# Expert output bias as one product outside the block loop, 23 blocks per phase, and batch 2 routed ahead of block 0

## The chip, the cores and the metric

The kernel runs on one core of one Trainium2 chip. The metric is the time of one execution on the device, in microseconds (us). An execution has five compute engines that run their own instruction streams and meet at semaphores: TensorE (PE, with its weight loads as PEld), VectorE (DVE), ScalarE (ACT), GpSimd (POOL) and SyncE (SP), which here issues most of the DMA transfers.

## What is computed

Four batches of 512 tokens of width 128 go through two layers. Each layer is a cross attention with a residual, and then a feed-forward part with a residual; that of the second layer is a mixture of experts:

```
probs = softmax(x_flat @ gate_w.T); topk_probs, topk_idx = top_k(probs, 2)
hidden  = relu(x_flat @ w1[e] + b1[e])            # 8 experts, width 512
all_out = hidden @ w2[e] + b2[e]
y = sum over the token's 2 experts of all_out * topk_probs
```

## The kernel before

**Attention.** The rounds r = 0 to 7 (four batches, two layers) have eight steps p each. `round_step` writes down, for all engines at once, the order of their work; each engine walks through the same list and takes its own part. `ends_at(r)` says in which steps the end of the round before is done: the transposed output (`ot`), the output product (`o`, L1241) and the residual (`resid`, L934 on VectorE).

**Routing.** The batch's logits, softmax, choice of two experts (`choose 0` to `choose 3`), a count (`count`, TensorE) and places (`place`) are worked out in small VectorE operations. GpSimd then scatters each token's row twice to a table in HBM that is sorted by expert (L658, eight indirect DMAs a batch). A row also holds the token's weight for each expert and the row to which its result goes. Two batches make a phase. `block_table` (parts 0 to 3) then works out which 128 rows each block reads; part 0 gives the places of the padding rows, which SP copies (L486, L487), eight copies a phase.

**Blocks.** A phase has 24 blocks of 128 sorted rows (16 full ones and 8 for the last, partly filled block of each expert), 48 in all. One block takes:

- SP: `load_block` (L593) reads its rows into one of eight buffers.
- TensorE: transpose (L1273); first product w1 (L1280, four matmuls, recorded as eight passes); second product w2 (L1288, also eight).
- VectorE: copy of the transposed rows (`take_up`, L1141), copy of the expert's w1 (`own_weights`, L1146), and `finish`: the destination rows (L1151) and the bias b2 added to the second product (L1152).
- ScalarE: the relus (L873) and the multiplication by the weight (`weigh`, L865).
- GpSimd: `send_results` (L739) scatters the 128 result rows to HBM.

The order on TensorE in `block_at(n)` is: transpose of block n+1, first product of n, second product of n-1. VectorE does its copies for n and n+1 and the finish of n-2; ScalarE the relus of n and then the weigh of n-2. A second product waits for the relus of its block and for the VectorE addition of two blocks earlier, which frees its PSUM bank.

**The order around the blocks** is the list `LATE`, written out by hand. Batches 0 and 1 (phase 0) are routed during the last two rounds. Batch 2 is transposed and its logits taken ahead of block 0, and its choice, count and place lie between blocks 0 and 4; batch 3 follows between blocks 2 and 13, and the parts of the second block table after blocks 13 to 16. On SP, 17 blocks are loaded, then come the eight padding copies of phase 1, then the other blocks. `combine(b)` adds the two result rows of each token of a batch; batches 0 and 1 are combined before blocks 40 and 43.

Of the kernel before, what the change touches and what calls it, by code (L numbers as in the profile page):

```python
# [10 lines left out]
TILES = SEQ // 128  # L11
# [15 lines left out]
def tiles_of(r, tiles):  # L27
# [17 lines left out]
            (7, 0): [("tile 2", 1), ("tile 3", 1), ("count", 0), ("place", 0)], (7, 1): [("transpose", 1)], (7, 2): [("logits", 1)],  # L45
            (7, 3): [("exp", 1), ("choose", 1)], (7, 5): [("stats", 2), ("count", 1)], (7, 6): [("place", 1)]}
# [18 lines left out]
def ends_at(r):  # L65

    return (4, 5, 5) if r % BATCH >= BATCH - 2 or r > BATCH else (5, 6, 7)
# [48 lines left out]
PHASES, PADS_AT, RESULTS_AT = 2, 17, 36  # L116
# [6 lines left out]
def tiles_routed(b, *tiles):  # L123
    return [("route", "tile %d" % t, b) for t in tiles]


LATE = [("values", LAST, 3), ("evac", LAST, 1), *tiles_routed(B2, 0, 1, 2, 3),
        ("nt", LAST, 1), ("norm", LAST, 1), ("table", 0, 1), ("bt", LAST), ("ot", LAST), ("route", "transpose", B2),
        ("o", LAST), ("route", "logits", B2), ("table", 0, 2), ("resid", LAST), ("route", "stats", B3), ("route", "exp", B2),
        ("warm", 1), ("table", 0, 3), ("first rows",), *blocks(0), ("route", "choose 0", B2), ("route", "choose 1", B2),  # L130
        *blocks(1), ("route", "choose 2", B2), ("route", "choose 3", B2), *blocks(2), ("route", "count", B2),
        *tiles_routed(B3, 0, 1), *blocks(3), ("route", "place", B2), *tiles_routed(B3, 2, 3), *blocks(4),
        ("route", "transpose", B3), *blocks(5), ("route", "logits", B3), *blocks(6), ("route", "exp", B3),
        *blocks(7), ("route", "choose 0", B3), *blocks(8), ("route", "choose 1", B3), *blocks(9), ("route", "choose 2", B3),
        *blocks(10), ("route", "choose 3", B3), *blocks(11), ("route", "count", B3), *blocks(12), ("route", "place", B3),
        *blocks(13), ("table", 1, 0), *blocks(14), ("table", 1, 1), *blocks(15), ("table", 1, 2), *blocks(16), ("table", 1, 3),
        *blocks(*range(17, 40)),
        ("combine", 0), *blocks(40, 41, 42), ("combine", 1), *blocks(*range(43, 48)), ("last blocks",),
# [12 lines left out]
TOKEN_TILES = BATCH * TILES  # L151
REGION = TOKENS // PHASES + 128
# [12 lines left out]
def pixart_blocks(nc, io, out):  # L165
# [3 lines left out]
    with ExitStack() as ctx:  # L169
# [66 lines left out]
        e_b2 = sb("e_b2", [128, EXPERTS * DIM])  # L236
# [123 lines left out]
        ys_done = sem("ys_done")  # L360
# [14 lines left out]
        def use_of(item):  # L375

            kind, *which = item
            if kind == "route":
                name = {"transpose": "rt", "logits": "rl", "count": "rc"}.get(which[0])
                return (name, which[1]) if name else None  # L380
            return item if kind in ("k", "v", "q", "tr", "a", "mt", "nt", "bt", "o", "ftr", "fp", "fq", "fo") else None
# [113 lines left out]

        def experts_at(eng, n):

            if n % PHASE_BLOCKS == 0:
                eng.wait_ge(table_done, n // PHASE_BLOCKS + 1)
            if n % UNROLL == 0:  # L500
                experts[eng] = experts_of(eng, n // UNROLL)
            return experts[eng]
# [6 lines left out]
        def _(sp):  # L509
# [74 lines left out]
            def load_block(n):  # L584
                u, phase = n % UNROLL, n // PHASE_BLOCKS
                if n % PHASE_BLOCKS == 0:
# [4 lines left out]
                first = sp.value_load(blk_row[0:1, n:n + 1], min_val=0, max_val=PHASES * PHASE_ROWS - 128)  # L591
                wait(sp, ys_weighed, n - UNROLL + 1)
                sp.dma_start(rows[:, u], sorted_rows[bass.ds(first, 128), :]).then_inc(rows_in[u], 16)  # L593
# [12 lines left out]
            pad_experts(sp, 1, range(EXPERTS))  # L606
            for n in range(PADS_AT, RESULTS_AT):
                load_block(n)
            for u in range(UNROLL):
                sp.wait_ge(ys_sent[u], 16 * TURNS // PHASES)  # L610
            load_results(0)
            load_results(1)
            for n in range(RESULTS_AT, BLOCKS):
# [3 lines left out]
            for u in range(UNROLL):  # L617
                sp.wait_ge(ys_sent[u], 16 * TURNS)
# [7 lines left out]
        def _(pool):  # L626
# [109 lines left out]
            def send_results(n):  # L736
                u = n % UNROLL
                pool.wait_ge(ys_weighed, n + 1)
# [9 lines left out]
            for t in range(TILES):  # L748
                scatter_rows(2, t)
                send_results(t)  # L750
            for t in range(TILES):
                scatter_rows(3, t)
                send_results(TILES + 2 * t)
                send_results(TILES + 2 * t + 1)
            for n in range(3 * TILES, BLOCKS):
# [3 lines left out]
        def _(act):  # L759
            def stage(kind, *which):  # L760
# [75 lines left out]
                elif kind == "route":  # L836
                    route(*which)
                elif kind == "block":
# [24 lines left out]
            def weigh(n, u, e):  # L863
                act.wait_ge(ys_done, n + 1)
                nc.scalar.activation(ys[:, u], ys[:, u], ACT.Identity,  # L865
                                     scale=rows[:, u, bass.ds(e + WEIGHT, 1)]).then_inc(ys_weighed, 1)

            def hidden_block(n):
                u, e = n % UNROLL, experts_at(act, n)
                act.wait_ge(zt_ready, n + 1)  # L870
                wait(act, y_ready, n - 1)
                for i in range(FF_BLOCKS):
                    ins = nc.scalar.activation(ht[:, u % 2, i], mring[:, u % 2, 128 * i:128 * i + 128], ACT.Relu,  # L873
                                               bias=e_b1[:, bass.ds(e[u] * FF_BLOCKS + i, 1)])
                ins.then_inc(ht_done, 1)
                if n >= 2:
                    weigh(n - 2, (u - 2) % UNROLL, e[u - 2])

            def last_blocks():
                for u in (UNROLL - 2, UNROLL - 1):  # L880
                    weigh(BLOCKS - UNROLL + u, u, experts[act][u])
# [14 lines left out]
        def _(dve):  # L896
# [48 lines left out]
            def stage(kind, *which):  # L945
# [61 lines left out]
                elif kind == "last blocks":  # L1007
                    last_blocks()
# [26 lines left out]
            def route(stage, b):  # L1035
# [32 lines left out]
                elif stage == "choose 3":  # L1068
# [6 lines left out]
                    dve.wait_ge(selected, b + 1)  # L1075

# [3 lines left out]
                elif stage == "place":  # L1080
# [9 lines left out]
                    wait_drained(dve, "rc", b)  # L1090
                    for k in range(TOPK):
# [4 lines left out]
            def block_table(phase, part):  # L1096
# [23 lines left out]
                else:  # L1120
# [5 lines left out]
                    chained(V.tensor_tensor(blk_f[:, 2], blk_f[:, 2], digit, ALU.mult))  # L1126
                    chained(V.tensor_reduce(turn_f[:, t0:t1], blk_f[:, 2].rearrange("p (t u) -> p t u", u=UNROLL), AX.X, ALU.add))
# [20 lines left out]
            def finish(n, u, e, turn):  # L1148
                wait(dve, ys_sent[u], 16 * turn)
                dve.wait_ge(y_ready, n + 1)  # L1150
                nc.vector.tensor_copy(goes_to[:, u:u + 1], rows[:, u, bass.ds(e + GOES, 1)])  # L1151
                nc.vector.tensor_tensor(ys[:, u], sc[:, u % 2, 0:DIM], e_b2[:, bass.ds(e * DIM, DIM)],  # L1152
                                        ALU.add).then_inc(ys_done, 1)

            def block_at(n):
                u, e = n % UNROLL, experts_at(dve, n)
                own_weights(n, u, e[u])
                if n + 1 < BLOCKS:
                    take_up(n + 1, (u + 1) % UNROLL)
                if n >= 2:  # L1160
                    finish(n - 2, (u - 2) % UNROLL, e[u - 2], (n - 2) // UNROLL)

            def last_blocks():
                for u in (UNROLL - 2, UNROLL - 1):
# [321 lines left out]
```

## Time and profile before

| | us |
|---|---|
| three runs | 370.88, 372.16, 372.78; median 372.16 |
| the profiled execution | 373.3, of which the span of the trace is 371.0 |
| TensorE busy | 293.3 (79% of the span) |
| VectorE busy | 208.4 (56%) |
| ScalarE busy | 196.7 (53%) |
| GpSimd busy | 142.0 (38%) |
| attention and first layer, to the start of block 0 | about 241 |
| blocks, from the first product of block 0 to that of block 47 | 113.2 |

The busy shares are means over stages that differ. Between 300 and 337 us TensorE is busy without a gap; between 240 and 293 us it is not.

### The profile page before, as it was taken

The numbers are of one execution on the slowest core, as the hardware profiler recorded it, in microseconds if no ns is written. First come the engines' busy times: TensorE is split into PE (matmuls) and PEld (weight loads), VectorE is DVE, ScalarE is ACT, GpSimd is POOL, SyncE is SP. The second block draws the span as 40 slices with busy tenths as digits, with TensorE's granted clock in tenths as the row PEclk, the third lists the DMA queues.
The fourth block names the chain that finished last, engine by engine and source line by source line (L and its number), as shares of the span: only waits on it lengthen the run. The fifth ranks groups of instructions, "written<-read, shape, count | busy, mean of one in ns | idle before, by whom it ended". The sixth has DMA issues, their size and how long they took to land.

```text
span 371.0 us, 7082 instructions
## 1 busy us (share of the span) xinstructions
PE 293.3 (79%) x1784; PEld 199.4 (54%) x1784; DVE 208.4 (56%) x729; ACT 196.7 (53%) x481; POOL 142.0 (38%) x187
## 2 busy tenths in 40 slices
PE   8877889979776687888989787197886799999950
PEld 3344345433433343543536344096785799998950
DVE  7686534764527348654574775464574455556622
ACT  7214567557575250266767764045654377776650
POOL 4663340133123206031010377406617775454450
PEclk9999989999999589589999999779997699999995
DMA  7421202018700201120200012212203332442314
GB/s 250 145 86 51 88 4 88 27 32 329 327 1 2 87 2 57 36 87 7 87 4 0 5 57 85 76 41 73 78 27 109 111 92 76 125 137 70 102 44 170
DMA packets 19697, 30.36 MB, mean 82 GB/s; under 512 B 4354, under 2 KB 12586, under 8 KB 19370
## 3 DMA queue, kind: packets, MB, share of 16 engines
q1 hardware_dynamic: 16618, 23.89, 19.3%
q0 software_dynamic: 2608, 5.67, 4.4%
q10 hardware_dynamic: 432, 0.35, 0.3%
q8 instruction: 16, 0.26, 0.3%
q14 instruction: 23, 0.19, 0.2%
HBM read 15.54 MB, written 8.91 MB: 66 GB/s over the span
## 4 chain that ended last, share of the span: by engine, by line
PE 57%; DVE 18%; issue 7%; ACT 6%; SPq 5%; DMA 4%; POOL 2%; DVEq 1%; ACTq 0%; POOLq 0%
PE mring L1280 11%; PE sc L1288 10%; PE nd L1232 7%; PE sc L1219 6%; PE mring L1208 5%; DVE maxima L953 5%; PE ring L1197 3%; SPq L487 2%; PE ring L1333 2%; PE sc L1304 2%; DVE xn L913 2%; SPq L486 2%; PE ring L1241 2%; ACT probs L769 2%; PE ring L1348 2%
## 5 line engine op out<-in xcount | busy, mean ns | idle before, releaser
L769 ACT ACTIVATE probs<-sc 77x512 f32<-77x512 f32 x128 | 68.4, 589 | 39.0 <-PE sc L1219 38.8
L873 ACT ACTIVATE probs<-mring,e_b 128x128 f32<-128x128 f32 x192 | 55.0, 368 | 54.2 <-PE mring L1280 53.5
L953 DVE TENSOR_REDUCE maxima<-mring 128x4 f32<-128x308 f32 x128 | 56.3, 474 | 40.6 <-PE mring L1208 37.5
L1280 PE MATMUL mring<-xs,hid 128*128 128x128 f32 x384 | 54.9, 289 | 9.1 <-DVE hid L1146 9.1
L739 POOL DMA_INDIRECT results<-probs,goes_to x48 | 47.5, 990 | 32.8 <-ACT probs L865 26.4
L1280 PEld LDWEIGHTS mring<-xs,hid 128*128 128x128 f32 x384 | 49.5, 201 | 11.7 <-DVE hid L1146 11.6
L1288 PE MATMUL sc<-w,probs 128*128 x384 | 54.8, 288 | 0.8 <-ACT probs L873 0.7
L664 POOL TENSOR_SCALAR ln_var<-ln_mv 128x4 f32<-128x4 f32 x16 | 3.7, 231 | 131.3 <-DVE ln_mv L904 131.1
L1208 PE MATMUL mring<-ka,qs 128*128 128x308 f32 x128 | 43.0, 388 | 13.1 <-DVE maxima L953 11.1
L1219 PE MATMUL sc<-qs,ka 128*77 128x512 f32 x128 | 49.1, 459 | 3.3 <-ACT probs L769 3.3
L1288 PEld LDWEIGHTS sc<-w,probs 128*128 128x128 f32 x384 | 48.7, 199 | 2.3 <-issue 1.5
L658 POOL DMA_INDIRECT sorted_rows<-hid,slots x32 | 31.3, 978 | 36.8 <-DVE slots L1094 28.0
L1208 PEld LDWEIGHTS mring<-ka,qs 128*128 128x128 f32 x128 | 25.4, 203 | 36.1 <-DVE maxima L953 23.8
L1232 PE MATMUL nd<-probs,vm 128*32 128x512 f32 x256 | 34.1, 603 | 3.6 <-ACT nds L795 2.8
L1219 PEld LDWEIGHTS sc<-qs,ka 128*77 128x77 f32 x128 | 17.7, 153 | 18.8 <-ACT probs L769 14.2
L1146 DVE COPY hid<-w 128x512 f32 x48 | 20.5, 428 | 6.6 <-issue 1.8
L865 ACT ACTIVATE probs<-probs,hid 128x128 f32<-128x128 f32 x48 | 19.9, 415 | 2.4 <-DVE probs L1152 2.3
L1141 DVE COPY xs<-sc 128x128 f32<-128x128 f32 x24 | 7.0, 291 | 22.9 <-PE sc L1273 22.8
L1304 PE MATMUL sc<-zeros 128*128 128x512 f32 x28 | 16.2, 709 | 1.5 <-DVE zeros L1175 1.5
L1141 DVE COPY xs<-nd 128x128 f32<-128x128 f32 x24 | 7.0, 290 | 17.5 <-PE nd L1273 17.5
L1197 PE MATMUL ring<-ident,xn 128*128 128x128 f32 x48 | 9.1, 322 | 7.9 <-DVE xn L913 6.4
L650 POOL CAST ka<-ks 32x308 fp32r<-32x308 f32 x28 | 12.6, 451 | 7.2 <-PE sc L1219 4.1
(141 smaller groups left out, 408.4 us busy)
## 6 DMA issues: line engine op xcount, KB each, us to landing
qs<-qh SPq DMA_DIRECT2D x16, 256.0 KB, 2.4
w<-in_w SPq DMA_DIRECT2D x2, 2048.0 KB
hid<-sorted_rows SPq DMA_DIRECT2D x48, 72.0 KB, 1.9
qs<-ql SPq DMA_DIRECT2D x8, 256.0 KB, 2.3
probs<-results SPq DMA_DIRECT2D x4, 512.0 KB, 4.3
sorted_rows<-in_pad_rows SPq DMA_DIRECT2D x2, 576.0 KB, 14.6
sorted_rows<-in_pad_rows SPq DMA_DIRECT2D x16, 72.0 KB, 2.2
x<-in_x SPq DMA_DIRECT2D x4, 256.0 KB, 4.0
```

Source lines behind the costliest of these rows:

```text
L658: pool.indirect_dma_start(out=sorted_rows, out_offset=bass.IndirectOffsetOnAxis(ap=to, axis=0), in_=xm[:, b % 2, t], in_offset=None).then_ ...
L739: pool.indirect_dma_start(out=results, out_offset=bass.IndirectOffsetOnAxis(ap=goes_to[:, u:u + 1], axis=0), in_=ys[:, u], in_offset=None) ...
L769: nc.scalar.activation(probs[0:CTX, g % PROB_SLOTS], sc[0:CTX, g % SC_BANKS], ACT.Exp).then_inc(exp_done, 1)
L873: ins = nc.scalar.activation(ht[:, u % 2, i], mring[:, u % 2, 128 * i:128 * i + 128], ACT.Relu, bias=e_b1[:, bass.ds(e[u] * FF_BLOCKS + i, ...
L953: drains(nc.vector.tensor_reduce(maxima[:, r % 2, t, c::GROUPS], src, AX.X, ALU.max), "a", r, i)
L1146: nc.vector.tensor_copy(w1_own[:, u % 2], w1[:, bass.ds(e * FF, FF)]).then_inc(w1_copied, 1)
L1208: fills(nc.tensor.matmul(bank("a", r, i)[:, 0:PER_GROUP * CTX], qs[:, r % Q_SLOTS, c, 128 * t:128 * t + 128], ka[:, r % KA_SLOTS, c], star ...
L1219: nc.tensor.matmul(sc[0:CTX, g % SC_BANKS], ka[:, r % KA_SLOTS, c, CTX * j:CTX * j + CTX], qs[:, r % Q_SLOTS, c], start=True, stop=True).t ...
L1232: ins = nc.tensor.matmul(nd[32 * j:32 * j + 32], vm[:, b, c, j], probs[:, (HEADS * r + PER_GROUP * c + j) % PROB_SLOTS], start=(c % 2 == 0 ...
L1280: ins = nc.tensor.matmul(mring[:, u % 2, 128 * i:128 * i + 128], w1_own[:, u % 2, 128 * i:128 * i + 128], xs[:, u % 2], start=True, stop=True)
L1288: ins = nc.tensor.matmul(sc[:, u % 2, 0:DIM], ht[:, u % 2, i], w2[:, bass.ds(e * FF + i * DIM, DIM)], start=(i == 0), stop=(i == FF_BLOCKS ...
L1304: nc.tensor.matmul(sc[:, 0], zeros[:, 0:128], zeros[:], start=True, stop=True)
```

## The change

1. VectorE no longer adds b2 in each block. ScalarE's weigh reads the second product in PSUM and writes the weighed rows; the second product now waits for the weigh (`ys_weighed`) of two blocks earlier. The destination copy moves to block n itself, with a semaphore `goes_known` of its own.
2. The bias comes in once a batch: `shares` (four TensorE transposes of the 128x8 weights of the chosen experts, and one ScalarE copy) and `biases` (four TensorE products of these with the 8x128 b2, and one VectorE addition of 128x512 onto x). The stages stand between blocks 24 and 36. The tile `e_b2` shrinks from 128x1024 to 8x128.
3. Each phase has 23 blocks (46 in all), since at most 7 experts can need a block more than their full ones.
4. Batch 2 is chosen ahead of block 0, batch 3 is routed two blocks earlier, `place` and the last part of `block_table` are cut in two, and TensorE gets three warm-up products ahead of the first rows instead of one.
5. SP issues one padding copy of phase 1 and then one block, in turn, for blocks 17 to 22. GpSimd sends the results of blocks 0 to 5 before it scatters batch 3.
6. `ends_at` changes for the rounds 2 and 5.

```diff
 def ends_at(r):
-    return (4, 5, 5) if r % BATCH >= BATCH - 2 or r > BATCH else (5, 6, 7)
+    return (4, 5, 5) if r % BATCH == BATCH - 1 or r == ROUNDS - 2 else (5, 6, 6) if r == BATCH + 1 else (5, 6, 7)
...
+LATE = [("values", LAST, 3), ("evac", LAST, 1), *routed(B2, *TILE_STAGES),
+        ("nt", LAST, 1), ("norm", LAST, 1), ("table", 0, 1), ("bt", LAST), ("ot", LAST), *routed(B2, "transpose"),
+        ("table", 0, 2), *routed(B2, "logits"), ("o", LAST), *routed(B2, "exp"), ("table", 0, 3), ("table", 0, 4),
+        ("resid", LAST), *routed(B3, "stats"), *routed(B2, "choose"), *routed(B3, *TILE_STAGES), ("warm", 3), ("first rows",),
+        *blocks(0), *routed(B2, "count"), *blocks(1), *routed(B3, "transpose"), *routed(B2, "place 0"), *blocks(2),
+        *routed(B2, "place 1"), *routed(B3, "logits"), *blocks(3), *routed(B3, "exp"), *blocks(4), *routed(B3, "choose 0"),
+        *blocks(5), *routed(B3, "choose 1"), *blocks(6), *routed(B3, "choose 2"), *blocks(7), *routed(B3, "choose 3"),
+        *blocks(8), *routed(B3, "count"), *blocks(9), *routed(B3, "place 0"), *blocks(10), *routed(B3, "place 1"),
+        *blocks(11), ("table", 1, 0), *blocks(12), ("table", 1, 1), *blocks(13), ("table", 1, 2), *blocks(14), ("table", 1, 3),
+        *blocks(15), ("table", 1, 4), *blocks(*range(16, 25)), ("shares", 0), *blocks(25, 26), ("biases", 0), *blocks(27),
+        ("shares", 1), *blocks(28, 29), ("biases", 1), *blocks(30), ("shares", 2), *blocks(31, 32), ("biases", 2), *blocks(33),
+        ("shares", 3), *blocks(34, 35), ("biases", 3), *blocks(36, 37, 38),
+        ("combine", 0), *blocks(39, 40, 41), ("combine", 1), *blocks(*range(42, 46)), ("last blocks",),
...
 SP, load_block
                 wait(sp, ys_weighed, n - UNROLL + 1)
+                wait(sp, goes_known, n - UNROLL + 1)
...
-            pad_experts(sp, 1, range(EXPERTS))
+            for e in range(EXPERTS):
+                pad_experts(sp, 1, (e,))
+                if PADS_AT + e < PHASE_USED:
+                    load_block(PADS_AT + e)
...
 GpSimd
+            scatter_rows(2, 0, 1)
+            send_results(0)
+            scatter_rows(2, 2)
+            send_results(1)
+            scatter_rows(2, 3)
+            for n in range(2, 6):
+                send_results(n)
             for t in range(TILES):
                 scatter_rows(3, t)
...
 ScalarE
             def weigh(n, u, e):
-                act.wait_ge(ys_done, n + 1)
-                nc.scalar.activation(ys[:, u], ys[:, u], ACT.Identity,
+                act.wait_ge(y_ready, n + 1)
+                wait(act, ys_sent[u], 16 * (n // UNROLL))
+                nc.scalar.activation(ys[:, u], sc[:, u % 2, 0:DIM], ACT.Identity,
                                      scale=rows[:, u, bass.ds(e + WEIGHT, 1)]).then_inc(ys_weighed, 1)
...
 VectorE
+                elif kind == "biases":
+                    b, = which
+                    wait_full(dve, "biases", b)
+                    drains(nc.vector.tensor_tensor(x[:, b].rearrange("p t d -> p (t d)"), bank("biases", b),
+                                                   x[:, b].rearrange("p t d -> p (t d)"), ALU.add), "biases", b)
...
-                nc.vector.tensor_tensor(ys[:, u], sc[:, u % 2, 0:DIM], e_b2[:, bass.ds(e * DIM, DIM)],
-                                        ALU.add).then_inc(ys_done, 1)
...
 TensorE, second_product
                 pe.wait_ge(ht_done, n + 1)
-                wait(pe, ys_done, n - 1)
+                wait(pe, ys_weighed, n - 1)
...
+                elif kind == "biases":
+                    b, = which
+                    wait_drained(pe, "shares", b)
+                    wait_bank(pe, "biases", b)
+                    for t in range(TILES):
+                        ins = nc.tensor.matmul(bank("biases", b)[:, 128 * t:128 * t + 128],
+                                               xtm[0:EXPERTS, 128 * t:128 * t + 128], e_b2[:], start=True, stop=True)
+                    fills(ins, "biases", b)
```

## Rows read from the trace of the kernel before

**Rows 1.** Stretches: length, busy of PE, PEld, DVE, ACT, POOL; PEclk; DMA share, GB/s.

```profile
250.00:270.00 20.00, 16.31 (x137) 15.20 (x136) 11.19 (x51) 11.66 (x40) 11.93 (x12) 1.00 0.23 70
284.00:286.00 2.00, 2.00 (x11) 1.95 (x10) 1.11 (x4) 1.20 (x5) 1.70 (x2) 0.50 0.43 143
300.00:337.00 37.00, 37.00 (x322) 36.35 (x321) 19.94 (x76) 26.84 (x95) 20.48 (x22) 1.00 0.35 105
```

**Rows 2.** Chain of waits up to block 0: start, length, what.

```profile
224.03 0.11 DVE pad_at L1103
...
237.14 1.91 DMA hid<-sorted_rows
```

**Rows 3.** Timeline, PE: first products of blocks 0, 2, 5, 6, 15, 16, 24, 40, 47.

```profile
241.28 2.08 PE L1280 MATMUL mring<-xs,hid 128*128 128x128 f32 x8 [0.67 <-DVE hid L1146]
...
246.76 1.06 PE L1280 MATMUL mring<-xs,hid 128*128 128x128 f32 x8
...
255.19 1.06 PE L1280 MATMUL mring<-xs,hid 128*128 128x128 f32 x8
...
258.95 1.16 PE L1280 MATMUL mring<-xs,hid 128*128 128x128 f32 x8 [0.86 <-DVE hid L1146]
...
283.04 1.50 PE L1280 MATMUL mring<-xs,hid 128*128 128x128 f32 x8 [2.44 <-DVE hid L1146]
...
290.30 1.92 PE L1280 MATMUL mring<-xs,hid 128*128 128x128 f32 x8
...
307.52 1.11 PE L1280 MATMUL mring<-xs,hid 128*128 128x128 f32 x8
...
339.95 1.16 PE L1280 MATMUL mring<-xs,hid 128*128 128x128 f32 x8 [0.68 <-DVE hid L1146]
...
354.47 1.06 PE L1280 MATMUL mring<-xs,hid 128*128 128x128 f32 x8
```

**Rows 4.** Timeline, PE and ACT: two blocks of the steady stretch.

```profile
333.31 1.06 PE L1280 MATMUL mring<-xs,hid 128*128 128x128 f32 x8
...
334.63 1.14 ACT L873 ACTIVATE probs<-mring,e_b 128x128 f32<-128x128 f32 x4 [0.57 <-PE mring L1280]
...
335.65 0.42 ACT L865 ACTIVATE probs<-probs,hid 128x128 f32<-128x128 f32 x1
...
336.10 0.97 PEld L1288 LDWEIGHTS sc<-w,probs 128*128 128x128 f32 x8
...
337.21 1.06 PE L1280 MATMUL mring<-xs,hid 128*128 128x128 f32 x8
```

**Rows 5.** Timeline, DVE: the take-ups of two consecutive blocks, routing between them.

```profile
268.48 0.28 DVE L1141 COPY xs<-nd 128x128 f32<-128x128 f32 x1
...
270.81 0.29 DVE L1141 COPY xs<-sc 128x128 f32<-128x128 f32 x1 [0.35 <-PE sc L1273]
```

**Rows 6.** Stretches as in rows 1: choose 3 of batch 3; table part 2.

```profile
268.90:270.00 1.10, 1.10 (x12) 1.10 (x12) 0.99 (x6) 0.01 (x1) 0.00 (x0) 1.00 0.00 0
283.30:284.80 1.50, 1.50 (x11) 1.50 (x11) 1.34 (x5) 0.00 (x0) 1.20 (x2) 0.63 0.32 113
```

**Rows 7.** Chain of waits: logits of batch 3; registers at a new turn.

```profile
257.13 0.81 PE ring L1256 x8
...
257.97 0.20 DVE lmax L1046
...
262.62 0.31 DVEq L466
```

**Rows 8.** Timeline: padding copies on SP, one send on POOL.

```profile
277.89 9.54 SPq L487 DMA_DIRECT2D sorted_rows<-in_pad_rows  x8
...
280.00 0.96 POOL L739 DMA_INDIRECT results<-probs,goes_to  x1 [0.30 <-issue]
```

**Rows 9.** Timeline: rounds 2 and 5, around the residual.

```profile
83.70 0.66 PE L1197 MATMUL ring<-ident,xn 128*128 128x128 f32 x4 [1.40 <-DVE xn L913]
...
186.39 0.69 DVE L934 TENSOR_TENSOR x<-ring,xb 128x512 f32<-128x512 f32 x1 [3.04 <-PE ring L1241]
```

More of the change, by code:

```diff
@@ L44 @@
             (6, 5): [("stats", 1), ("choose", 0)], (6, 7): [("tile 0", 1), ("tile 1", 1)],
-            (7, 0): [("tile 2", 1), ("tile 3", 1), ("count", 0), ("place", 0)], (7, 1): [("transpose", 1)], (7, 2): [("logits", 1)],
-            (7, 3): [("exp", 1), ("choose", 1)], (7, 5): [("stats", 2), ("count", 1)], (7, 6): [("place", 1)]}
+            (7, 0): [("tile 2", 1), ("tile 3", 1), ("count", 0), ("place 0", 0), ("place 1", 0)], (7, 1): [("transpose", 1)],
+            (7, 2): [("logits", 1)], (7, 3): [("exp", 1), ("choose", 1)], (7, 5): [("stats", 2), ("count", 1)],
+            (7, 6): [("place 0", 1), ("place 1", 1)]}
 ON_VECTOR = (0, 1, 2, 4, 5, 6, 7, 8, 9, 10)
@@ L115 @@
 B2, B3, LAST = BATCH - 2, BATCH - 1, ROUNDS - 1
-PHASES, PADS_AT, RESULTS_AT = 2, 17, 36
+PHASES, PADS_AT, RESULTS_AT = 2, 17, 35
 def blocks(*which):
     return [("block", n) for n in which]
[L123 to L138, printed above, removed]
@@ L380, in use_of @@
                 return (name, which[1]) if name else None
-            return item if kind in ("k", "v", "q", "tr", "a", "mt", "nt", "bt", "o", "ftr", "fp", "fq", "fo") else None
+            return item if kind in ("k", "v", "q", "tr", "a", "mt", "nt", "bt", "o", "ftr", "fp", "fq", "fo",
+                                            "shares", "biases") else None
         uses = [u for u in map(use_of, SCHEDULE) if u]
@@ L837, in stage @@
                     route(*which)
+                elif kind == "shares":
+                    b, = which
+                    wait_full(act, "shares", b)
+                    wait_full(act, "rl", BATCH - 1) if b == 0 else wait_full(act, "biases", b - 1)
+                    drains(nc.scalar.activation(xtm[0:EXPERTS], bank("shares", b)[0:EXPERTS], ACT.Identity), "shares", b)
                 elif kind == "block":
@@ L1090, in route @@
                     wait_drained(dve, "rc", b)
+                elif stage == "place 1":
                     for k in range(TOPK):
@@ L1146, in own_weights @@
                 nc.vector.tensor_copy(w1_own[:, u % 2], w1[:, bass.ds(e * FF, FF)]).then_inc(w1_copied, 1)
[L1148 to L1151, printed above, removed]
-                nc.vector.tensor_tensor(ys[:, u], sc[:, u % 2, 0:DIM], e_b2[:, bass.ds(e * DIM, DIM)],
-                                        ALU.add).then_inc(ys_done, 1)
             def block_at(n):
-                u, e = n % UNROLL, experts_at(dve, n)
-                own_weights(n, u, e[u])
-                if n + 1 < BLOCKS:
+                u = n % UNROLL
+                experts_at(dve, n)
+                own_weights(n, u, expert_of(dve, n, n))
+                if n + 1 < USED:
                     take_up(n + 1, (u + 1) % UNROLL)
[L1160 to L1164, printed above, removed]
-                    finish(BLOCKS - UNROLL + u, u, experts[dve][u], TURNS - 1)
+                wait(dve, ys_sent[u], 16 * (n // UNROLL))
+                nc.vector.tensor_copy(goes_to[:, u:u + 1], rows[:, u, bass.ds(expert_of(dve, n, n) + GOES, 1)]).then_inc(goes_known, 1)
             def combine(b):
@@ L1322, in stage @@
                     turn_rows(0, 0, 0)
+                elif kind == "shares":
+                    b, = which
+                    pe.wait_ge(shared, b + 1)
+                    wait_bank(pe, "shares", b)
+                    for t in range(TILES):
+                        ins = nc.tensor.transpose(bank("shares", b)[0:EXPERTS, 128 * t:128 * t + 128], share[:, TILES * b + t],
+                                                  ident[:])
+                    fills(ins, "shares", b)
+                elif kind == "biases":
+                    b, = which
+                    wait_drained(pe, "shares", b)
+                    wait_bank(pe, "biases", b)
+                    for t in range(TILES):
+                        ins = nc.tensor.matmul(bank("biases", b)[:, 128 * t:128 * t + 128],
+                                               xtm[0:EXPERTS, 128 * t:128 * t + 128], e_b2[:], start=True, stop=True)
+                    fills(ins, "biases", b)
                 elif kind == "block":
```

82 lines of the change are left out of this document (48 added, 34 removed).

## The prediction, as it was put on record

> **What bounds the kernel now.** I read the stretches first, then the chain of waits, then the timeline of the block loop, since the change lies almost wholly in that loop. The loop has two halves of different kind. From 300 to 337 us TensorE has no gap [rows 1]; there a block costs what TensorE and its waits cost. From block 0 to block 24 the first products start 307.52 - 241.28 = 66.24 us apart, 2.76 us a block; from block 24 to block 47 it is 46.95 us, 2.04 a block [rows 3]. So the first half loses some 17 us to things other than products.
>
> The chain of waits says how block 0 comes to start: from the padding places (224.03) through SP's eight copies and the first row load (237.14) [rows 2]. VectorE's routing is not on that path.
>
> In the steady half more than TensorE's own work sets the pace. The first products start 333.31 and 337.21, two blocks in 3.90 us, 1.95 each. The relus start 1.32 after their first product, end 1.14 later, and 0.33 after that (335.77 to 336.10) TensorE starts to load weights for the second product; 1.11 later the next-but-one first product begins [rows 4]. 1.32 + 1.14 + 0.33 + 1.11 = 3.90: this loop through ScalarE sets the two-block period exactly. TensorE's own work would allow about 1.90.
>
> **Cost in the steady half: the weigh joins that loop.** The second product now waits for the weigh of two blocks earlier, and the weigh stands behind the relus in ScalarE's queue. It ends 0.30 after them (336.07 against 335.77) [rows 4]. The 0.33 is sequencer work behind the wait, so it stays. The loop becomes 4.20 for two blocks, 2.10 a block, +0.15. The weigh reads PSUM instead of SBUF, which might give back a few hundredths; an added wait may take them. Bounds: 1.95 (if the weigh were early enough) and 2.2. I take 2.10.
>
> **Cost: the bias work, four times.** Shares: four transposes, at 0.1 a pass (0.81 for eight [rows 7]) 0.4 us of TensorE; the ScalarE copy (under the 1.14 of four relus with as many elements a lane [rows 4]; I take 0.6) runs while TensorE is at this and its other work. Some of the 0.4 disappears in TensorE's new slack of 0.2 a block; I take 0.3. Biases: eight passes, and then VectorE adds 128x512 (0.69, as the residual [rows 9]) before it copies w1 for the next block, for which TensorE waits. The trace has such a step: the logits of batch 3 between the first products of blocks 5 and 6, which lie 3.76 apart [rows 3], 1.81 above the steady 1.95. In it TensorE spent 0.81 and VectorE 0.4, about two operations like that at 257.97 [rows 7]. With 0.95 and 0.69 instead it is 1.81 + 0.14 + 0.29 = 2.24. Sum 2.5 a batch, 10.0 us. Bounds: 0.4 a batch if VectorE's part were hidden and the small product cheap, 3.5 if shares and ScalarE's copy both showed in full. I take 2.5 since the logits step is the same form.
>
> The product has only 8 rows of contraction, where the logits have 128, and one may hope that it is cheaper. By the Trainium skill (TensorE: Matmul & The Clock Gate, LDWEIGHTS) a weight load is timed by its columns, not by the contraction, which would make an estimate of 8 x 0.107 = 0.85 us; a cost by rows would make 0.05, and the sum 3.6 us smaller over the four batches. No row here has 8 rows of contraction.
>
> **Gain: the first half.** I count from the first product of block 0, whose start the change leaves alone: the same copies are issued at the same place. The choice of batch 2 goes into VectorE's idle time before 239.7; if it did not fit, block 0 would be late by the overhang, at most its 3.4 us of operations (estimate from 0.99 for its last quarter and similar for the others [rows 6]).
>
> - Blocks 0 to 2: 5.48 now [rows 3]; count and four transposes move in, eight passes, 0.8: 6.3.
> - Block 2 to 3: the logits of batch 3, as now: 3.76.
> - A VectorE-bound block costs the routing piece plus a base. Now: 270.81 - 268.48 = 2.33 with 0.99 of routing, base 1.34 [rows 5, 6]; without the addition of 0.29 it is 1.05. Pieces up to 1.05 thus cost nothing above 2.10: both halves of place (about 1.0 each), exp, choose 0 to 2, table parts 0, 1, 3.
> - Blocks 3 to 7: 4 x 2.10 = 8.4. Block 7 to 8: choose 3 with the new share product and the registers of a turn (0.31 and two smaller ones, 0.5 [rows 7]): 1.05 + 1.0 + 0.2 + 0.5 = 2.8. Block 8 to 9, count: 2.4. Blocks 9 to 13: 8.4. Block 13 to 14, table part 2: 1.05 + 1.34 [rows 6] = 2.4. Block 14 to 15: 2.1. Block 15 to 16, part 4 (1.05, estimate: seven tiny operations at 0.15) and a turn: 2.6.
> - Blocks 16 to 23: 7 x 2.10 = 14.7, if rows are there.
>
> Sum 6.3 + 3.8 + 8.4 + 2.8 + 2.4 + 8.4 + 2.4 + 2.1 + 2.6 + 14.7 = 53.9 us from block 0 to block 23, against 66.2 to block 24 now: 12.3 gained, of which one block (2.0) is the dropped one. The largest single part is the wait of block 16: the copies took 9.54 on SP [rows 8] and blocks 15 and 16 lie 7.26 apart [rows 3].
>
> Are the rows there? Padding places known about 29 after block 0's product. SP then needs 1.3 a copy and 1.4 a load; block 22 lands at about 46, wanted at 50; block 23 issues after the last copy (47). It also needs batch 3's scatter. GpSimd needs 0.96 + 0.30 = 1.26 an operation [rows 8]; its 14 operations from place of batch 2 (8.5) end at 26, before place of batch 3 (28); 14 more end at 45.6, landed at 47.5; load, 2.2: 49.8, wanted at 52. The margin is 2 us. The send of block 12 ends just as VectorE wants its buffer for block 20.
>
> **Second half.** 22 steps from block 23 to 45 at 2.10 = 46.2; bias 10.0; the two combines 0.5 (the first leaves a gap of 0.68 at 339.95 [rows 3], and VectorE has 0.29 less now); turns 0.2. Sum 56.9, against 46.95 for 23 steps now: 10.0 lost.
>
> **The end** is unchanged: GpSimd sends the last three blocks back to back, 1.26 each, and the missing VectorE addition hides behind that.
>
> **Rounds 2 and 5.** In round 2 TensorE waits 1.40 for a normalisation that stands behind the residual [rows 9]; with the residual two steps later it no longer does. In round 5 the residual and batch 0's statistics behind it come a little later, while a short TensorE wait disappears. I take -0.7 together; bounds -1.9 and +1.
>
> **Sum.** -12.3 + 10.0 - 0.7 = -3.0 us. On the profiled span of 371.0 that is 368.0 (373.3 to 370.3 for its execution); the median of the three runs is 372.16, so 369.2. A change of 0.5%, 1.9 us, is what a measurement of this kernel can tell from none.
>
> **Rivals.**
> 1. *The bias work or the weigh's wait hides* (0.20). For it: TensorE has small gaps around each; against: the 3.90 loop adds up exactly. If the block stays at 1.95, 34 blocks x 0.15 = 5 us less: 364; if only VectorE's bias addition hid, 4 x 1 less: 365.
> 2. *Block 23's rows come late* (0.14; slower). Place: SP's load of block 23 behind the scatter of batch 3, behind the sends of blocks 2 to 5 in GpSimd's queue. It decides once that scatter ends over 2 us later than worked out, for example if place of batch 3 slips or each copy and load take turns at 2.6 us against 2.1 a block. A slip of 5 gives 3, and a gap like the 2.44 before block 15 puts TensorE at 0.50 of its clock [rows 1, 3]: two blocks at 3.6, +3: 375.
> 3. *The clock falls in the bias gaps* (0.05; slower). Each bias leaves TensorE idle for 1.2 us. Now a gap of 2.44 stands before a stretch at 0.50 (1.2 GHz), while 250 to 270 us, with a gap of 0.86, keeps 1.00 (2.4 GHz) [rows 1, 3]. If it fell, about two blocks each at +1.65: +13, 382. The Trainium skill (TensorE: Matmul & The Clock Gate, Why this matters for your kernels) warns of idle gaps between bursts; by this trace gaps of this size are mostly too short.
> 4. *No measurable change* (0.11 by itself): the early half gives 2 us less, for instance because VectorE's base stays at 1.3.
>
> The forecast has 0.50; its own range is 366.5 to 372. Below 370.3 lie two thirds of it and rival 1: 0.56. Within 0.5% (370.3 to 374.0): 0.15 of it, rival 4 and part of 2: 0.28. Slower: 0.16. The range for 8 in 10 is 364.5 to 374.5.
>
> **What the profile after would show.** Block 0's first product at the same distance from the padding places; first products of blocks 0 and 23 about 54 apart; no gap of microseconds before block 16 and no PEclk of 0.5 there; two-block period 4.2 with the second product's weight load 0.33 behind the weigh; each bias block 4.3 to 4.6 instead of 2.1, with VectorE's copy of w1 as releaser. A two-block period of 3.9, bias blocks under 3, or a late block 23 would prove me wrong.

## The result, and the profile after

The change made the kernel slower, by 1.3%: 376.92 us median (376.49 to 378.85) against 372.47, a ratio of 1.0131 with a 95% interval of 1.0076 to 1.0186. The forecast was 369.2, and faster. A second measurement of the same kernel gave 1.0096 (1.0042 to 1.0149). The span of the profiled execution went from 371.0 to 377.0 us.

The timeline of TensorE shows where it went. These are the first products of the blocks 0, 23, 24, 27, 28, 37 and 45 in the changed kernel; they answer to [rows 3].

```profile
240.94 2.08 PE L1313 MATMUL mring<-xs,hid 128*128 128x128 f32 x8 [0.47 <-DVE hid L1188]
...
296.45 1.06 PE L1313 MATMUL mring<-xs,hid 128*128 128x128 f32 x8
...
298.39 1.06 PE L1313 MATMUL mring<-xs,hid 128*128 128x128 f32 x8
...
307.59 1.59 PE L1313 MATMUL mring<-xs,hid 128*128 128x128 f32 x8 [0.95 <-DVE hid L1188]
...
311.66 1.06 PE L1313 MATMUL mring<-xs,hid 128*128 128x128 f32 x8
...
342.71 1.05 PE L1313 MATMUL mring<-xs,hid 128*128 128x128 f32 x8
...
359.89 1.06 PE L1313 MATMUL mring<-xs,hid 128*128 128x128 f32 x8
```

| stretch | before, us | predicted | after |
|---|---|---|---|
| start of block 0 | 241.28 | 240.6 | 240.94 |
| block 0 to 24, now 0 to 23 | 66.24 | 53.9 | 55.51 |
| from there to the last block's product | 46.95 | 56.9 | 63.44 |
| from there to the end of the span | 16.5 | 16.5 | 17.1 |

The first half gained 10.7 us, as forecast within 1.6. The second half lost 16.5, where 10.0 was forecast. Blocks 24 to 37, among which the four biases lie, take 342.71 - 298.39 = 44.32 us.

The view by stretches answers to [rows 1] (its last three columns are the granted clock as a share, the DMA share and GB/s):

```profile
250.00:270.00 20.00, 17.90 (x148) 16.58 (x148) 11.80 (x51) 11.09 (x41) 13.99 (x15) 1.00 0.28 80
284.00:286.00 2.00, 2.00 (x20) 2.00 (x19) 0.84 (x4) 1.11 (x5) 1.39 (x3) 1.00 0.38 107
285.00:297.00 12.00, 11.52 (x98) 10.96 (x97) 4.62 (x17) 8.38 (x30) 9.23 (x10) 1.00 0.36 105
307.00:308.00 1.00, 0.41 (x3) 0.42 (x4) 1.00 (x5) 0.00 (x0) 0.31 (x1) 1.00 0.24 80
308.00:309.00 1.00, 1.00 (x8) 1.00 (x7) 0.12 (x1) 0.00 (x0) 0.00 (x0) 0.57 0.06 16
309.00:311.00 2.00, 2.00 (x11) 1.84 (x11) 0.00 (x0) 1.40 (x5) 0.00 (x0) 0.50 0.03 8
```

The stall before block 16 and its slow stretch are gone: 284 to 286 us stood at 0.50 and now stands at 1.00. But the steady stretch from 285 to 297 has gaps on TensorE (11.52 of 12), and behind the first bias the clock falls from 1.00 to 0.50, that is from 2.4 to 1.2 GHz. The timeline around that bias, TensorE and VectorE:

```profile
305.23 1.15 PE L1369 MATMUL ring<-e_b,xtm 8*128 8x128 f32 x8
...
306.42 0.69 DVE L1046 TENSOR_TENSOR x<-ring,x 128x512 f32<-128x512 f32 x1 [2.99 <-PE ring L1369]
307.02 0.51 DVE L1188 COPY hid<-w 128x512 f32 x1
...
307.59 1.59 PE L1313 MATMUL mring<-xs,hid 128*128 128x128 f32 x8 [0.95 <-DVE hid L1188]
...
308.97 1.92 PE L1321 MATMUL sc<-w,probs 128*128 x8
...
310.68 1.04 PE L1361 MATMUL ring<-ident,share 128*8 128x128 f32 x4
```

The wait is the one predicted: product, addition 0.69, copy of w1, first product, and 4.71 us from block 26 to 27. What the forecast did not have stands behind it: a second product of 1.92 instead of 1.06, transposes of 1.04 instead of 0.60, and 4.07 us from block 27 to 28. In this trace the clock falls behind all four biases; the block behind the last has no shares and takes 3.40.

The steady period, to be set against [rows 4]:

```profile
289.88 1.06 PE L1313 MATMUL mring<-xs,hid 128*128 128x128 f32 x8
...
291.20 1.14 ACT L908 ACTIVATE probs<-mring,e_b 128x128 f32<-128x128 f32 x4 [0.54 <-PE mring L1313]
...
292.21 0.39 ACT L898 ACTIVATE probs<-sc,hid 128x128 f32<-128x128 f32 x1
...
293.03 0.97 PEld L1321 LDWEIGHTS sc<-w,probs 128*128 128x128 f32 x8
...
294.14 1.06 PE L1313 MATMUL mring<-xs,hid 128*128 128x128 f32 x8
```

From the first product it is 1.32 to the relus, 1.40 to the end of the weigh (292.60), 0.43 to the weight load, 1.11 to the next-but-one first product: 4.26 for two blocks. The loop goes through the weigh, as predicted.

### The profile page after: what moved, and what is told of

The parts are those of the page before. It is cut to its first block, busy times and chain, and to the rows that moved or that the text cites. A ratio compares the mean times of both kernels' runs of the same rounds, so it can differ in the third digit from the quotient of the medians.

```text
span 377.0 us, 7041 instructions
## 1 busy us (share of the span) xinstructions
PE 307.4 (82%) x1802; PEld 207.9 (55%) x1802; DVE 197.6 (52%) x683; ACT 194.4 (52%) x475; POOL 140.2 (37%) x185
## 4 chain that ended last, share of the span: by engine, by line
PE 59%; DVE 16%; issue 8%; ACT 6%; DMA 4%; SPq 3%; POOL 2%; DVEq 1%; POOLq 0%; ACTq 0%
PE mring L1313 12%; PE sc L1321 12%; PE nd L1265 7%; PE sc L1252 6%; PE mring L1241 5%; DVE maxima L989 5%; PE ring L1230 3%; PE ring L1382 2%; DVE xn L949 2%; ACT probs L796 2%; DVE ln_stats L937 2%; PE ring L1397 2%; PE ring L1274 2%; PE ring L1434 1%; DVE hid L1188 1%
## 5 line engine op out<-in xcount | busy, mean ns | idle before, releaser
L908 ACT ACTIVATE probs<-mring,e_b 128x128 f32<-128x128 f32 x184 | 52.5, 368 | 55.0 <-PE mring L1313 55.0
L762 POOL DMA_INDIRECT results<-probs,goes_to x46 | 45.2, 982 | 50.4 <-ACT probs L898 33.8
L1337 PE MATMUL sc<-zeros 128*128 128x512 f32 x32 | 18.5, 715 | 1.5 <-DVE zeros L1208 1.5
L898 ACT ACTIVATE probs<-sc,hid 128x128 f32<-128x128 f32 x46 | 17.6, 383 | 1.5 <-PE sc L1321 1.5
```

The costliest lines, as they stand in the source:

```text
L762: pool.indirect_dma_start(out=results, out_offset=bass.IndirectOffsetOnAxis(ap=goes_to[:, u:u + 1], axis=0), in_=ys[:, u], in_offset=None) ...
```

## The experiments

All start from the changed kernel. The first three ask why the second half costs so much. Each ratio is to the kernel before on the same chip; the medians come from several chips, on which the kernel before took 372.5 to 374.1 us.

**Full rows.** The bias product sums over 128 rows of its operands instead of 8; the added rows of b2 are zeros.

```diff
-        e_b2 = sb("e_b2", [EXPERTS, DIM])
+        e_b2 = sb("e_b2", [128, DIM])
...
-                                               xtm[0:EXPERTS, 128 * t:128 * t + 128], e_b2[:], start=True, stop=True)
+                                               xtm[:, 128 * t:128 * t + 128], e_b2[:], start=True, stop=True)
```

> The changed kernel, with the bias product taken over 128 rows (b2 padded with rows of zeros) instead of 8; nothing else differs. In the changed kernel the granted clock falls to 0.50 right behind each bias product, for 3.4 us, and the block after it takes 4.07 us. Theory A (the clock falls because a product with 8 rows of contraction counts as little work): the clock stays at 1.00, the block after a bias takes 2.5 us, the kernel is 4 x 1.6 = 6 us faster than the changed one: about 370.5. Theory B (the clock falls because of the gap of 0.95 us behind the product): the clock falls as before, about 376.9.

370.22 us median (368.95 to 373.13), ratio 0.9936 (0.9888 to 0.9985): 6.7 under the changed kernel, as theory A has it. The clock stays at 1.00 behind all four biases, though each gap is still there (1.01 us). TensorE's timeline at the first bias, and the stretch behind it:

```profile
306.08 1.06 PE L1369 MATMUL ring<-e_b,xtm 128*128 128x128 f32 x8
...
308.25 1.16 PE L1313 MATMUL mring<-xs,hid 128*128 128x128 f32 x8 [1.01 <-DVE hid L1188]
309.25 1.06 PE L1321 MATMUL sc<-w,probs 128*128 x8
```

```profile
308.00:312.00 4.00, 3.75 (x33) 3.66 (x34) 1.57 (x7) 1.83 (x6) 0.49 (x2) 1.00 0.10 29
```

The product takes no longer with 128 rows than with 8 (0.89 against 1.08 us to the transpose behind it). The block behind it takes 2.44 instead of 4.07, and the bias block itself, ahead of any fall, 4.43 instead of 4.71.

**Addition later.** The product with 8 rows again; VectorE's addition behind its copies for the next block.

```diff
-                    wait_full(dve, "biases", b)
-                    drains(nc.vector.tensor_tensor(x[:, b]..., bank("biases", b), x[:, b]..., ALU.add), "biases", b)
+                    pending.append(b)
...
                 nc.vector.tensor_copy(goes_to[:, u:u + 1], ...).then_inc(goes_known, 1)
+                while pending:
+                    add_bias(pending.pop())
```

> The changed kernel, with VectorE's addition of the bias put behind its three copies of the next block, so that TensorE's first product does not wait for it; product and shares as they are. Theory A (8 rows count as little work): the clock still falls behind the bias product, and only the wait of 1.2 us goes, four times: about 372. Theory B (the gap): no gap, no fall of the clock: 4 x (1.2 + 1.6) = 11 us faster, 366. In both, the bias block falls from 4.7 to about 3.4 us before any slow clock.

367.85 us (367.65 to 370.64), ratio 0.9876 (0.9797 to 0.9955). Timeline and stretch at the first bias:

```profile
304.44 1.15 PE L1375 MATMUL ring<-e_b,xtm 8*128 8x128 f32 x8
...
305.69 1.06 PE L1319 MATMUL mring<-xs,hid 128*128 128x128 f32 x8
```

```profile
305.00:309.00 4.00, 4.00 (x37) 3.79 (x36) 2.00 (x7) 1.84 (x6) 0.95 (x1) 1.00 0.21 57
```

There is no gap at any of the four biases, and no fall of the clock, although the 8-row product is there. The bias block takes 3.6 us, and blocks 24 to 37 take 33.3 instead of 44.32: 11.0 less, as theory B worked out. By the medians it is 9.1. So neither theory holds alone: the clock fell at 8 rows with a gap (the changed kernel), and not at 128 rows with a gap, nor at 8 rows without one.

How regular is it? Five of the traces have the 8-row product with a gap at all four biases, 20 places in all: the changed kernel, its second measurement, three banks, ends as before and copies in a row. The clock fell at 16 of them. The four that kept it had gaps of 0.86 us, but four others with 0.85 or 0.86 did not keep it. This is one that did, in the second measurement; the next block's first product starts 2.44 later:

```profile
329.47 1.16 PE L1313 MATMUL mring<-xs,hid 128*128 128x128 f32 x8 [0.86 <-DVE hid L1188]
```

Nor do 128 rows guard against every gap. The kernel before waits 1.64 us behind such products and keeps 1.00 [rows 1]:

```profile
252.75 1.16 PE L1280 MATMUL mring<-xs,hid 128*128 128x128 f32 x8 [1.64 <-DVE hid L1146]
```

But in the second measurement of the bias in the block the clock fell behind a gap of 1.22 at block 3, with no 8-row product anywhere. What ran ahead of that gap were the logits of batch 3 (128 rows, but only 8 columns) and a transpose. The first measurement of that kernel has the same work and the same gap there, and kept its clock.

```profile
248.96 1.16 PE L1323 MATMUL mring<-xs,hid 128*128 128x128 f32 x8 [1.22 <-DVE hid L1191]
251.00:253.00 2.00, 2.00 (x12) 2.00 (x11) 1.01 (x6) 0.93 (x5) 1.70 (x2) 0.50 0.26 84
```

**No bias.** The output lacks b2.

```diff
-        *blocks(15), ("table", 1, 4), *blocks(*range(16, 25)), ("shares", 0), *blocks(25, 26), ("biases", 0), *blocks(27),
+        *blocks(15), ("table", 1, 4), *blocks(*range(16, 25)), *blocks(25, 26), *blocks(27),
... (the other shares and biases likewise, and combine's wait for them)
```

> The changed kernel without the stages shares and biases: b2 is left out of the output. It prices the bias work whole: between the first products of blocks 24 and 37 the changed kernel takes 44.3 us where 13 blocks at 2.125 are 27.6, so 16.7 us should go, 360.2. If part of the slow clock or of the waits belongs to the ordinary blocks, less goes. Against the kernel before (372.5) it should be 12 us faster.

361.92 us (358.32 to 363.69), ratio 0.9675 (0.9581 to 0.9769). By the medians the bias work costs 15 us as placed, nearly 4 a batch; in the trace blocks 24 to 37 take 27.7 instead of 44.32, the 16.7 worked out.

**Three banks.** The second product goes round three PSUM banks instead of two.

```diff
... (the transposes of the rows now share one bank)
-                wait(pe, ys_weighed, n - 1)
+                wait(pe, ys_weighed, n - 2)
                 for i in range(FF_BLOCKS):
-                    ins = nc.tensor.matmul(sc[:, u % 2, 0:DIM], ...
+                    ins = nc.tensor.matmul(sc[:, n % 3, 0:DIM], ...
```

> The changed kernel, with the second product written to three PSUM banks in turn instead of two (the transposes of the rows share one bank), so that it waits for the weigh of three blocks earlier, which ends one block sooner. Theory (the weigh in ScalarE's queue lengthens the two-block period from 3.90 to 4.25): the period comes back to about 3.9 and some 30 blocks gain 0.17 each, 5 us: 372. Rival (the period is longer because the second product now shares PSUM with ScalarE's reading, or because of the copy of w1): the period stays at 4.25, 376.9.

373.56 us (370.43 to 375.88), ratio 0.9990 (0.9942 to 1.0037). Its timeline:

```profile
289.65 1.06 PE L1313 MATMUL mring<-xs,hid 128*128 128x128 f32 x8
...
290.08 0.38 ACT L898 ACTIVATE probs<-sc,hid 128x128 f32<-128x128 f32 x1
290.54 0.97 PEld L1321 LDWEIGHTS sc<-w,probs 128*128 128x128 f32 x8
```

Between the first products of blocks 16 and 23 the changed kernel takes 296.45 - 281.36 = 15.09 us and this one 14.17 (281.44 to 295.61), 2.16 and 2.02 a block. In its steady stretch a second product now starts without a pause behind the first, so the loop through the weigh did set the longer period. The gain is 3.4 us by the medians, of the 5 expected, and 4 to 5 by the ratios. Part of it is not the loop's: in this trace the clock kept 1.00 behind the first of the four biases.

**Bias in the block.** VectorE adds b2 in each block as in the kernel before; the rest of the change stays.

```diff
... (shares and biases gone as above; the weigh waits for ys_done and reads ys)
+            def finish(at, n):
+                u = n % UNROLL
+                dve.wait_ge(y_ready, n + 1)
+                nc.vector.tensor_tensor(ys[:, u], sc[:, u % 2, 0:DIM], e_b2[:, bass.ds(expert_of(dve, at, n) * DIM, DIM)],
+                                        ALU.add).then_inc(ys_done, 1)
... (TensorE, second_product)
-                wait(pe, ys_weighed, n - 1)
+                wait(pe, ys_done, n - 1)
```

> The changed kernel with the bias put back where it was: VectorE adds b2 of 128x1024 in each block, the weigh reads SBUF, the second product waits for VectorE; shares and biases are gone. All the rest of the change (23 blocks, batch 2 ahead, copies in turn, order of the sends) stays. Theory (the reordering is worth about 12 us in the first half, the bias as a product costs more than it): blocks 0 to 23 in 54 to 55 us, then 1.95 a block as before and the two combines: 99.6 from the first to the last first product against 113.2 before, so about 13.5 us under the kernel before, a ratio of 0.964. Rival (the first half was made faster by the VectorE addition being gone): blocks 0 to 23 in 58 or more, ratio 0.975 or above.

361.34 us (360.58 to 362.31), ratio 0.9731 (0.9671 to 0.9791). First products of blocks 0, 23 and 45:

```profile
241.64 2.08 PE L1323 MATMUL mring<-xs,hid 128*128 128x128 f32 x8 [0.37 <-DVE hid L1191]
...
296.57 1.06 PE L1323 MATMUL mring<-xs,hid 128*128 128x128 f32 x8
...
341.32 1.06 PE L1323 MATMUL mring<-xs,hid 128*128 128x128 f32 x8
```

54.93 and 44.75, together 99.68 against the 99.6 worked out. So the rest of the change, which is the new order and the two blocks fewer, is worth 11 us (some 4 of them the two blocks, at 2 us each). The bias as a product, with the weigh's longer loop that comes with it, cost 15.6 us more than the additions that it took away. Even with the bias left out altogether the changed kernel is not faster than this one: 361.92, and 102.5 us from the first product of block 0 to that of block 45.

**Bias aside.** Three banks; two bias products ahead of block 0 and two behind the last block. It also has one warm-up product ahead of the first rows instead of three.

```diff
-        ("resid", LAST), *routed(B3, "stats"), *routed(B2, "choose"), *routed(B3, *TILE_STAGES), ("warm", 3), ("first rows",),
+        ("resid", LAST), *routed(B3, "stats"), ("biases", 0), ("biases", 1), *routed(B2, "choose"), *routed(B3, *TILE_STAGES), ("warm", 1), ("first rows",),
...
-        ("combine", 0), *blocks(39, 40, 41), ("combine", 1), *blocks(*range(42, 46)), ("last blocks",),
+        ("combine", 0), *blocks(39, 40, 41), ("combine", 1), *blocks(*range(42, 46)), ("last blocks",), ("biases", 2), ("biases", 3),
```

> The changed kernel with three PSUM banks for the second product, the shares in a tile of their own, taken at stages in which TensorE waits anyway, the bias products of batches 0 and 1 ahead of block 0 (where TensorE and VectorE wait for rows) and those of 2 and 3 behind the last block (where they wait for the results). Theory (each bias costs nothing where the engines idle): blocks 0 to 23 in 54, the later ones at 1.98, 98.3 in all against 113.2: about 15 us under the kernel before, ratio 0.960. Rival: the additions ahead of block 0 push its first product later by up to 1 us, and those at the end the combines by up to 2: ratio 0.968.

361.44 us (360.06 to 364.01), ratio 0.9730 (0.9649 to 0.9811). The rival was right in kind and too low. The timeline ahead of block 0:

```profile
234.25 3.78 PE L1369 MATMUL ring<-e_b,share_t 8*128 8x128 f32 x16
...
238.07 0.69 DVE L1046 TENSOR_TENSOR x<-ring,x 128x512 f32<-128x512 f32 x1 [1.01 <-PE ring L1369]
...
242.09 0.28 DVE L1183 COPY xs<-nd 128x128 f32<-128x128 f32 x1
```

The clock is at 0.50 there, and the sixteen passes of the two biases take 3.78 us. VectorE waits for them, chooses batch 2 only then, and takes up block 0's rows at 242.09 where it did so at 239.7 in the kernel before. Block 0's first product starts at 243.49, 2.5 later than in the changed kernel, where the rival had allowed 1. The idle time there was already spent on the choice. From the first product of block 0 to that of block 45 it is 99.3 us, 1.0 more than worked out.

**Ends as before.**

```diff
-    return (4, 5, 5) if r % BATCH == BATCH - 1 or r == ROUNDS - 2 else (5, 6, 6) if r == BATCH + 1 else (5, 6, 7)
+    return (4, 5, 5) if r % BATCH >= BATCH - 2 or r > BATCH else (5, 6, 7)
```

> The changed kernel with the end of the rounds 2 and 5 as in the kernel before. By the prediction the new order is worth 0.7 us: 377.6 against 376.9; round 2 shows the wait of 1.4 us for the normalisation again, and block 0's first product comes 0.7 later. Rival: it is worth nothing or costs time, 376.9 or less.

379.02 us (376.64 to 381.19), ratio 1.0217 (1.0148 to 1.0287). The wait is back:

```profile
84.55 0.66 PE L1230 MATMUL ring<-ident,xn 128*128 128x128 f32 x4 [1.42 <-DVE xn L949]
```

In the changed kernel the same transposes start at 80.97 without one. Yet block 0's product comes at 240.97 here and at 240.94 there. In other traces with the changed ends of the rounds and the same work ahead of block 0 it started anywhere from 238.88 to 242.73, the two measurements of the bias in the block alone at 241.64 and 238.88, and the intervals of the two ratios overlap. So a worth of 0.7 us can be neither shown nor excluded.

**Copies in a row.**

```diff
-            for e in range(EXPERTS):
-                pad_experts(sp, 1, (e,))
-                if PADS_AT + e < PHASE_USED:
-                    load_block(PADS_AT + e)
-            for n in range(PHASE_USED, RESULTS_AT):
+            pad_experts(sp, 1, range(EXPERTS))
+            for n in range(PADS_AT, RESULTS_AT):
```

> The changed kernel with SP's eight copies of phase 1 in a row again, then the loads of blocks 17 on. With the padding places known 1 us after block 11's product, block 17's rows land 12.5 to 13.3 us after that product and are wanted 11.6 after it: a wait of 1 to 2 us at block 16, 1 to 2 us on the time. Rival (the earlier routing had made room enough): no wait, same time as the changed kernel.

381.06 us (377.22 to 382.87), ratio 1.0241 (1.0139 to 1.0344). TensorE waits for the rows of block 17, and then runs at the slow clock:

```profile
283.24 0.48 PE L1303 MATMUL nd<-ident,hid 128*128 128x128 f32 x1 [2.77 <-DMA hid<-sorted_rows]
283.51 1.92 PE L1310 MATMUL mring<-xs,hid 128*128 128x128 f32 x8
```

Blocks 0 to 23 take 59.38 us instead of 55.51, 3.9 more; by the medians it is 4.1, though the intervals of the ratios overlap. The late rows were foreseen, at 1 to 2 us where the wait was 2.77. The slow clock behind them, 1.0 us more at the next block, was not.

**Bias at the end.** As bias aside, with all four products, additions and combines behind the last block.

```diff
-        ("shares", 3), *blocks(34, 35), ("biases", 3), *blocks(36, 37, 38),
-        ("combine", 0), *blocks(39, 40, 41), ("combine", 1), *blocks(*range(42, 46)), ("last blocks",),
+        *blocks(34, 35), *blocks(*range(36, 46)), ("last blocks",),
+        ("biases", 0), ("combine", 0), ("biases", 1), ("combine", 1), ("biases", 2), ("biases", 3),
         ("combine", 2), ("combine", 3)]
```

> The changed kernel with three PSUM banks for the second product, the shares at stages where TensorE waits anyway, and all four bias products, their additions and all four combines behind the last block, where TensorE and VectorE wait some 8 us for the results. Theory (bias work is free only where both engines wait and no block stands behind it): block 0 starts at 241, blocks 0 to 23 in 54, then 1.96 a block without the two combines, last first product 97.3 us after the first, end 17.4 us after that: span 355.9, about 357.8. Rival: the four additions and two combines do not fit into the wait and push the end by 1 to 3 us.

357.75 us (355.22 to 360.63), ratio 0.9604 (0.9500 to 0.9709); the first product of block 45 comes 335.32 - 237.65 = 97.7 us after that of block 0. The trace is of the fastest execution, with a span of 353.4 where 355.9 was expected, and owes that to block 0's start at 237.65 instead of 241, for which no run here shows a cause. The end, where most of the bias work is hidden:

```profile
339.35 3.15 PE L1370 MATMUL ring<-e_b,share_t 8*128 8x128 f32 x24
...
344.81 1.48 DVE L1047 TENSOR_TENSOR x<-ring,x 128x512 f32<-128x512 f32 x2
...
347.50 0.69 DVE L1204 TENSOR_TENSOR x<-x,probs 128x512 f32<-128x512 f32 x1 [1.21 <-DMA probs<-results]
```

The last addition ends at 346.3, and VectorE still waits 1.21 us for the results. From the last first product to the end of the span it is 18.1 us, against 17.1 in the changed kernel: four biases and two combines cost 1 us there at most.

**The changed kernel and the bias in the block again**, for comparison on one chip.

> The changed kernel itself, unaltered, on the chip of these runs, for the comparison with the two others of this call: 376.9, ratio 1.013.

> The kernel of e5 again (the reordering, with the bias added by VectorE in each block), for the comparison with the bias at the end: 361.3. Theory: the bias at the end is 3 us faster than this, 1.3 of it from the combines that no longer stand between blocks and the rest from VectorE's shorter blocks in the first half.

377.00 us (374.28 to 379.69), ratio 1.0096 (1.0042 to 1.0149), and 361.20 (358.42 to 362.17), ratio 0.9680 (0.9594 to 0.9766). The bias at the end is 3.4 us faster than in the block by medians, with three banks and two combines moved as well; the intervals overlap. It has the lowest median of all and is faster than both given kernels.

## Why the prediction was wrong, point by point

**The start of block 0**: 240.6 by the forecast, 240.94 in the trace. The choice of batch 2 fitted into VectorE's idle time; it ended at 237.9, and the rows were taken up at 239.34. Bias aside shows how little room was left there. That the start agrees to 0.3 us is in part luck, since it varied from 238.88 to 242.73 over traces with this order.

**The first half** was 53.9 predicted, 55.5 measured. The wait of block 16 went as said, rows were in time, and nothing was late in the queues; undoing the alternation of copies and loads costs 3.9 us in the trace. The miss of 1.6 lies mostly in blocks that were put at 2.10: those from block 3 to 7 and from 9 to 13 came to 8.8 and 8.9 us where 8.4 each was said, and those from 16 to 23 to 15.1 where it was 14.7. That VectorE's pieces of about 1 us did not hide wholly is a likely reason for the first two, which no run isolates.

**The weigh in the loop** held as a mechanism: 4.20 predicted, 4.26 measured. The weigh ended 0.04 earlier and the sequencer's part was 0.43, not 0.33. Three banks took most of it back (2.02 a block).

**The bias, four times 2.5**, is the term that failed: it priced the product, the addition and the wait, and put the slow clock behind them at nothing. Blocks 24 to 37 take 44.32 us; 13 steps at 2.125, half the period of 4.25 (292.20 to 296.45), are 27.6, and without the bias work that stretch took 27.7. So 16.7 us are left for four batches, 4.2 each, instead of 10.0. With 128 rows the same stretch is 37.0 us (299.35 to 336.37), so 9.4 or 2.35 a batch: the predicted wait and work were right to 0.15 a batch. Of the other 7.3 us, 6.3 are in the four blocks behind a bias, which run at the slow clock (4.07, 4.07, 4.02 and 3.40 against 2.44, 2.44, 2.43 and 2.00). The remaining 1.1 are in the four bias blocks ahead of the fall, where the product with 8 rows took 1.08 instead of 0.89; why, no run shows. The parts sum to -10.7 + 16.5 - 0.3 + 0.6 = +6.0, the measured difference of the spans; with the stretch of full rows in place it would be -1.3. By the ratio, full rows are some 2.4 us under the kernel before. The slow clock is thus what turned the sign.

**The rival of the falling clock** (chance 0.05, 382) named the place and was set aside because the rows showed a gap of 0.86 behind which the clock stayed at 1.00. That gap stood behind products over 128 rows. Here the gap of 0.95 stood behind a product over 8 rows and one transpose, and the two together brought the clock down. It cost one block at each bias, about 1.6 us, and not the two blocks with 3.3 of the estimate. The Trainium skill (TensorE: Matmul & The Clock Gate, Why this matters for your kernels) warns of idle gaps between bursts. The traces agree in that removing the gap kept the clock. But the gaps that it warns of are longer than the 0.85 to 0.98 us that were enough here, and the measurement decides. What runs ahead of the gap counts too, since 1.01 us behind 128 rows did no harm at four biases.

**The 8-row product** costs no less time than a full one; the hope of a cheap one was rightly refused. Its eight passes took 1.08 us where the sum had 0.95, and those over 128 rows 0.89.

**Rounds 2 and 5**, -0.7: the wait in round 2 went and came back when the change was undone, but block 0's start moved by 0.3 us in the one case and by nothing in the other, less than it scatters. Not settled, and small.

**The forecast of the sum** hung on two terms of 10 and 12 us with opposite sign. An error of 0.2 us a block or 2 us a bias decides its sign, and the chance of 0.16 for slower was too low for that. The chance of 0.56 for faster is also not what it is added up from: two thirds of 0.50 and the 0.20 of rival 1 are 0.53.

What stays open: why the clock fell at 16 of the 20 biases and not at the other four, why it fell at a gap of 1.22 in one trace of the bias in the block and not at the same place in the other, and what of a chip's 1 to 2% of scatter comes from that.

## What to carry to other kernels

When work is taken out of a loop and done once, ask which wait it makes where it is put: here four products of 1 us cost 4 us each between blocks, and at most 1 us together behind the last one. Before moving a read of PSUM to another engine, add up the loop that frees the bank; one more bank can be worth more than the instruction that was saved. Price a gap on TensorE together with what runs just ahead of it, from a row that has both.

## What the runs showed of the hardware

- The granted clock fell from 2.4 to 1.2 GHz at 16 of 20 places with a product over 8 rows of contraction, one transpose and then 0.85 to 0.98 us of idle TensorE. It stayed at 2.4 at all four places with the same product and no idle time, and at all four with a product over 128 rows and 1.01 us of idle time.
- Without any such product, a gap of 1.64 us left the clock at 2.4 in the kernel before, and one of 1.22 us, behind products over 128 rows, brought it down in one of the two traces of the bias in the block. Gaps of 2.44 (before [rows 1, 3]) and 2.77 us (copies in a row) stood before stretches at 1.2.
- TensorE's weight load came 0.43 us after the end of ScalarE's weigh in the changed kernel, and 0.33 after the relus before.
- ScalarE's 128x128 operation took 0.38 to 0.39 us reading PSUM and 0.42 reading SBUF [rows 4].
